# A second pair by quarters in each chunk, and the A11 products of h on GpSimd

## The edit

U1 and U3 are both of kind O now, U0 and U2 both of kind E; no unit of kind N is left. The six additions by quarters and the four sums of a pair's weights (pair_sums) come twice per chunk on VectorE. The two products that make A11 of h in an O unit move from VectorE's to GpSimd's program, one ahead of GpSimd's other two products, one behind them. The sums of the next group's weights move in U3 into the gaps between the additions by quarters; both halves of the sums of Wd stand at the end of U3; D0 has two groups' sums and pair_sums. Loads of odd groups come in pieces, counted by two semaphores.

```diff
--- before.py
+++ after.py
@@ -95,7 +95,7 @@
 
 
 def kind(unit):
-    return "D" if unit[0] == "D" else "EONN"[unit[3]]
+    return "D" if unit[0] == "D" else "EO"[unit[3] % 2]
 
 
 N_O, N_AF, N_PL, N_CB, N_HA = [0], [0], [0], [0], [0]
@@ -129,9 +129,14 @@
     return 4 * k + ADDS[kind(UNITS[k])].index(name) + 1
 
 
+def in_pieces(n):
+
+    return n % 2 == 1 and n > 1
+
+
 def gu_count(n):
 
-    return sum(1 for i in range(n % NGU, n + 1, NGU) if i % GPC != GPC - 1)
+    return sum(1 for i in range(n % NGU, n + 1, NGU) if not in_pieces(i))
 
 
 def qa(k, name):
@@ -215,10 +220,10 @@
 
     def load_gu_ahead(n):
         for c0, c1 in ((0, 1024), (2048, 4096)):
-            g.dma_start(m.gu_raw(n)[:, c0:c1], m.wgu_h[n % NG, :, c0:c1]).then_inc(m.s_gx, 16)
+            g.dma_start(m.gu_raw(n)[:, c0:c1], m.wgu_h[n % NG, :, c0:c1]).then_inc(m.s_gx[n // 2 % 2], 16)
 
     def load_gu_rest(n):
-        g.dma_start(m.gu_raw(n)[:, 1024:2048], m.wgu_h[n % NG, :, 1024:2048]).then_inc(m.s_gx, 16)
+        g.dma_start(m.gu_raw(n)[:, 1024:2048], m.wgu_h[n % NG, :, 1024:2048]).then_inc(m.s_gx[n // 2 % 2], 16)
 
     def load_wd(n):
         for r in (T3, B11, B22, B21):
@@ -253,20 +258,30 @@
 
                 g.wait_ge(m.s_pr, pr(k, "v"))
                 g.wait_ge(m.s_cl, 4 * (N_O[k] + 1))
-                load_gu_rest(n - 1 + NGU)
-                if chunk(unit):
+                if n - 1 + NGU < NP * NG:
+                    load_gu_rest(n - 1 + NGU)
+                if chunk(unit) and unit[3] == 1:
                     load_wd(chunk(unit))
+            def h_first(g01):
+                g.wait_ge(m.s_sl, sl(k, ("q0", "q1")[g01]))
+                g.wait_ge(m.s_q, qa(k, ("q21", "q12")[g01]))
+                g.tensor_tensor(m.H(A11, n - 1 + g01), m.q_x(g01, 0), m.q_x(g01, 1), op=ALU.mult).then_inc(m.s_ha, 1)
+
+            if kind(unit) == "O":
+                h_first(0)
             blocks = ((S3, "c21", 4, 5), (A22, "c22", 2, 3))
             for blk, name, tg, tu in blocks[::-1] if kind(unit) == "N" else blocks:
                 g.wait_ge(m.s_sl, sl(k, name))
                 g.wait_ge(m.s_c, ca(k, name + "_1"))
                 g.tensor_tensor(m.H(blk, n), m.t(tg), m.t(tu), op=ALU.mult).then_inc(m.s_pl, 1)
-            if kind(unit) == "E":
+            if kind(unit) == "O":
+                h_first(1)
+            if n + NGU < NP * NG:
                 g.wait_ge(m.s_pr, PR0[k + 1])
-                load_gu_ahead(n + NGU)
-            elif n + NGU < NP * NG:
-                g.wait_ge(m.s_pr, PR0[k + 1])
-                load_gu(n + NGU)
+                if kind(unit) == "E":
+                    load_gu_ahead(n + NGU)
+                else:
+                    load_gu(n + NGU)
             for f in SENDS.get(k, ()):
                 send(f)
         else:
@@ -533,19 +548,27 @@
     def x_s4(ps):
         v.tensor_tensor(m.X(S4, ps), m.X(A12, ps), m.X(S2, ps), op=ALU.subtract).then_inc(m.s_xs, 1)
 
-    def gu_sums(n):
+    def gu_sums_13(n):
 
         w = lambda r: m.gu_sb[:, n % NGU, 1024 * r:1024 * (r + 1)]
-        if n % GPC == GPC - 1:
-            v.wait_ge(m.s_gx, 48 * (n // GPC + 1))
+        if in_pieces(n):
+            v.wait_ge(m.s_gx[n // 2 % 2], 48 * ((n // 2 + 1) // 2))
         else:
             v.wait_ge(m.s_gu[n % NGU], 16 * gu_count(n))
         v.tensor_tensor(w(T1), w(T3), w(B11), op=ALU.subtract).then_inc(m.s_cg, 1)
         v.wait_ge(m.s_cg, 4 * n + 1)
         v.tensor_tensor(w(T3), w(B22), w(T3), op=ALU.subtract).then_inc(m.s_cg, 1)
+
+    def gu_sums_24(n):
+
+        w = lambda r: m.gu_sb[:, n % NGU, 1024 * r:1024 * (r + 1)]
         v.tensor_tensor(w(T2), w(B22), w(T1), op=ALU.subtract).then_inc(m.s_cg, 1)
         v.wait_ge(m.s_cg, 4 * n + 3)
         v.tensor_tensor(w(T4), w(B21), w(T2), op=ALU.subtract).then_inc(m.s_cg, 1)
+
+    def gu_sums(n):
+        gu_sums_13(n)
+        gu_sums_24(n)
 
     def wd_sums(n, half):
 
@@ -574,7 +597,7 @@
         v.tensor_tensor(m.XQ(S4, ps), qt(1, 0), m.XQ(S2, ps), op=ALU.subtract).then_inc(m.s_xq, 1)
 
     def pair_sums(n):
-        i = n // GPC
+        i = n // 2
         if i:
 
             v.wait_ge(m.s_pr, PR0[UNITS.index(("U", (n - 1) // NG, (n - 1) % NG // GPC, (n - 1) % GPC)) + 1])
@@ -632,13 +655,15 @@
                 else:
                     v.tensor_tensor(y, y, m.a(k, x), op=ALU.add).then_inc(m.s_af, 1)
 
-            n = GPC * (chunk(unit) + 1)
-            if unit[3] == 0 and n < NP * NG:
+            if unit[3] == 0:
+                n = GPC * (chunk(unit) + 1)
+                gu_sums(n + 1)
                 pair_sums(n)
                 gu_sums(n + 2)
         else:
             n = group(unit)
             lastc = chunk(unit) == NC - 1
+            ahead = unit[3] == GPC - 1 and n + 1 < NP * NG
             if k == 1:
                 for b in range(4):
                     v.wait_ge(m.s_sst[b], 16 * (NM // 4))
@@ -650,16 +675,14 @@
                     v.wait_ge(m.s_q, qa(k, after))
                 v.tensor_tensor(m.qn(*at), m.qn(*at), m.bank_q(bank), op=ALU.add).then_inc(m.s_q, 1)
 
-            def h_first(g01):
-                v.wait_ge(m.s_sl, sl(k, ("q0", "q1")[g01]))
-                if g01:
-                    v.wait_ge(m.s_q, qa(k, "q12"))
-                v.tensor_tensor(m.H(A11, n - 1 + g01), m.q_x(g01, 0), m.q_x(g01, 1), op=ALU.mult).then_inc(m.s_ha, 1)
-
             if kd == "O":
                 add_q("q11", (0, 0), 5, "v", sn(k, "p"))
                 add_q("t21", (0, 1), 4, "w2", sn(k, "p"))
+                if ahead:
+                    gu_sums_13(n + 1)
                 add_q("t22", (1, 1), 5, "g1", sn(k, "r1"))
+                if ahead:
+                    gu_sums_24(n + 1)
                 add_q("q22", (1, 1), 4, "w3", sn(k, "r1"), "t22")
                 add_q("q21", (0, 1), 5, "g2", sn(k, "r1"), "t21")
             if kd == "N":
@@ -674,16 +697,12 @@
                 add_tmp("c21", m.c, "p4", 0, 4)
                 add_tmp("c22", m.a, "p5", 0, 2)
                 add_tmp("c22", m.a, "p5", 1, 2)
-                if kd == "O":
-                    h_first(0)
                 add_tmp("c21", m.c, "p4", 1, 4)
                 if kd == "O":
                     add_q("q12", (1, 0), 4, "w4", sn(k, "r0"))
             v.wait_ge(m.s_sl, sl(k, "a"))
             v.wait_ge(m.s_pr, pr(k, "p6", 1))
             v.tensor_tensor(m.H(A12, n), m.t(1), m.a(k, 1), op=ALU.mult).then_inc(m.s_af, 1)
-            if kd == "O":
-                h_first(1)
             if k == K_END0:
                 x_s2(1)
                 x_s1(1)
@@ -714,12 +733,12 @@
             if n == 0:
                 pair_sums(0)
                 gu_sums(2)
-            elif unit[3] == 0:
-                gu_sums(n + 1)
-            if unit[3] in (1, 2) and n + 2 < NP * NG:
+            if unit[3] == 1:
                 gu_sums(n + 2)
-            if unit[3] >= 2 and not lastc:
-                wd_sums(chunk(unit), unit[3] - 2)
+                pair_sums(n + 1)
+            if unit[3] == GPC - 1 and not lastc:
+                wd_sums(chunk(unit), 0)
+                wd_sums(chunk(unit), 1)
         for f in SCALES.get(k, ()):
             scale(f, 0, D, f + 1)
 
@@ -1054,7 +1073,7 @@
         m.s_s, m.s_se = sem("s_s"), sem("s_se")
         m.s_sst = [sem(f"s_sst{i}") for i in range(4)]
         m.s_gu = [sem(f"s_gu{i}") for i in range(NGU)]
-        m.s_gx = sem("s_gx")
+        m.s_gx = [sem("s_gx0"), sem("s_gx1")]
         m.s_wd = [sem(f"s_wd{i}") for i in range(4)]
         m.s_xs, m.s_cg, m.s_cw = sem("s_xs"), sem("s_cg"), sem("s_cw")
         m.s_pr = sem("s_pr")
```

## What the kernel has to compute

```python
def expert_step(acc, w):
    wg, wu, wd = w
    h = jax.nn.silu(x @ wg) * (x @ wu)
    return (acc + h @ wd, None)

xn = _layernorm(x, axis=-1)
s = _L0_attn_ref(xn, L0_attn_input_weights, L0_attn_output_weight)
g = _silu(_L0_ffn_ref(xn, L0_ffn_Wg, L0_ffn_Wu, L0_ffn_Wd))   # 8 experts, 1024 -> 4096 -> 1024
x = x + s * g
```

## The kernel as it stood

| | before |
|---|---|
| time, median of 2 runs | 5272.18 us (5243.76 to 5300.59) |
| time of the profiled execution | 4833.52 us |
| span of its slowest core | 4832.2 us (all cores 4812.7 to 4832.2) |
| granted TensorE clock, by core | 0.996 to 0.998 |
| TensorE busy | 4774.0 us (99%) |
| VectorE busy | 3560.5 us (74%) |
| ScalarE busy | 2115.5 us (44%) |
| GpSimd busy | 1613.5 us (33%) |
| chain that ended last | TensorE 96%, DMA 2%, VectorE 1% |

### Its profile

One profiled execution on the slowest core, in us unless ns is written; L12 is line 12 of the kernel. 1 busy time (PEld: TensorE's weight loads), 2 busy tenths in 40 slices (PEclk: granted clock), 3 DMA queues, 4 the chain that ended last, 5 costly groups with the idle time before them and its releaser, 6 DMA issues.

```text
span 4832.2 us, 80934 instructions; the slowest of 8 cores (4812.7 to 4832.2 us)
## 1 busy us (share of the span) xinstructions
PE 4774.0 (99%) x23168; PEld 2257.0 (47%) x23168; DVE 3560.5 (74%) x5625; ACT 2115.5 (44%) x3584; POOL 1613.5 (33%) x1683
## 2 busy tenths in 40 slices
PE   8999999999999999999999999999999999999999
PEld 4444444444444444444444444444444444444444
DVE  4477777777777777777787777777777777777776
ACT  5444444434444444444444444444444444444443
POOL 0133333333333333333332333333333333333332
PEclk9999999999999999999999999999999999999999
DMA  6564654555654654654657544544544544544544
GB/s 142 122 94 79 105 92 79 104 91 82 103 92 81 99 93 81 105 93 76 102 109 137 93 86 84 96 86 81 99 87 78 99 88 77 99 88 77 99 88 100
DMA packets 103289, 455.05 MB, mean 94 GB/s; under 512 B 11616, under 2 KB 11616, under 8 KB 77664
## 3 DMA queue, kind: packets, MB, share of 16 engines
q0 software_dynamic: 94752, 414.75, 50.7%
q1 hardware_dynamic: 8112, 35.13, 2.3%
HBM read 839.91 MB, written 24.64 MB: 179 GB/s over the span
## 4 chain that ended last, share of the span: by engine, by line
PE 96%; DMA 2%; DVE 1%; issue 0%; ACT 0%; POOL 0%; DVEq 0%; ACTq 0%; POOLq 0%; SPq 0%
PE psum L880 89%; PE psum L865 4%; DMA gu_sb<-wgu 1%; PE psum L794 1%; PE psum L765 1%; DMA gu_sb<-x 1%; PE psum L895 0%; PE psum L780 0%; DVE g_sb L603 0%; PE psum L755 0%; DVE tmp L611 0%; POOL h_sb L263 0%; DVE wd_sb L555 0%; ACT g_sb L484 0%; DVE g_sb L731 0%
## 5 line engine op out<-in xcount | busy, mean ns | idle before, releaser
L880 PE MATMUL psum<-xnT,gu_sb 128*128 128x512 f16 x7168 | 1684.4, 379 | 0.0
L880 PE MATMUL psum<-wd_sb,h_sb 128*128 128x512 bf16 x7056 | 1533.2, 379 | 0.0
L880 PE MATMUL psum<-x_sums,gu_sb 128*128 128x512 f16 x6144 | 1454.7, 380 | 18.1 <-DVE tmp L611 18.1
L263 POOL TENSOR_TENSOR h_sb<-tmp 128x512 bf16<-128x512 f32 x512 | 639.0, 1262 | 2128.0 <-ACT tmp L459 1079.7
L611 DVE TENSOR_TENSOR tmp<-tmp,psum 128x512 f32<-128x512 f32 x1528 | 1021.2, 685 | 247.6 <-PE psum L880 234.8
L452 ACT ACTIVATE tmp<-psum 128x512 f32<-128x512 f32 x1528 | 907.1, 599 | 395.0 <-PE psum L880 387.8
L880 PEld LDWEIGHTS psum<-wd_sb,h_sb 128*128 128x128 bf16 x7056 | 690.4, 98 | 832.5
L880 PEld LDWEIGHTS psum<-xnT,gu_sb 128*128 128x128 bf16 x7168 | 701.9, 98 | 806.2 <-issue 2.9
L880 PEld LDWEIGHTS psum<-x_sums,gu_sb 128*128 128x128 bf16 x6144 | 601.2, 98 | 719.6 <-issue 26.1
L285 POOL TENSOR_TENSOR g_sb<-g_sb,tmp 128x512 f32<-128x512 f32 x488 | 604.2, 1266 | 794.1 <-DVE tmp L611 794.1
L421 ACT ACTIVATE psum<-psum 128x512 f32<-128x512 f32 x508 | 289.8, 582 | 760.1 <-PE psum L880 641.8
(11 more groups left out here) (99 smaller groups left out, 2859.7 us busy)
## 6 DMA issues: line engine op xcount, KB each, us to landing
gu_sb<-wgu POOLq DMA_DIRECT2D x192, 1024.0 KB, 9.3
wd_sb<-wd POOLq DMA_DIRECT2D x256, 512.0 KB, 11.5
gu_sb<-wgu POOLq DMA_DIRECT2D x128, 256.0 KB, 4.9
gu_sb<-wgu POOLq DMA_DIRECT2D x64, 512.0 KB, 6.8
gu_sb<-x SPq DMA_DIRECT2D x19, 512.0 KB, 4.8
s_spill<-h_sb SPq DMA_DIRECT2D x16, 512.0 KB, 2.8
xnT<-s_spill SPq DMA_DIRECT2D x16, 512.0 KB, 10.7
out<-x SPq DMA_DIRECT2D x15, 512.0 KB, 5.1
```

Source lines behind the costliest of these rows:

```text
L263: g.tensor_tensor(m.H(blk, n), m.t(tg), m.t(tu), op=ALU.mult).then_inc(m.s_pl, 1)
L880: inst = p.matmul(out, lhs, rhs, start=(start and kt == 0), stop=(kt == 3), skip_group_check=True)
```

## A guess before measuring

It took TensorE to bound the kernel. Per chunk 3.3 us of waits less 0.4 saved gave 2.9, by 64 about 185 us, of which it took about 150: 5420 us, range 5270 to 5510.

## Timing with the edit

Change in run time: +10.1%.

The changed kernel is slower: its time is 1.1011 times that of the kernel before (95% interval 1.0992 to 1.103), 5323 us against 4833.5. The median of all 11 timed runs of the changed kernel is 5576.81 us (5320.82 to 5856.56).

A forecast was written before the change was run, and what follows sets the result against it.

The forecast's parts named there:

- The sum: Per chunk: 3.3 us lost in TensorE's waits, 0.4 won in matmuls; plus 2.9 by 64, about 185 us.
- a pair by quarters saves TensorE 0.43 us: TensorE, each of 64 chunks: an E and O pair takes 23.8 us, an N pair 24.2; 27 us saved in all.
- Taking the late A11 product away saves about 1.4 us: VectorE behind the O unit: its blocks of h are done 3.9 us after the unit's end on TensorE, not 5.3.
- p6 waits 1.8 us in U2 and 1.5 in U0: E units behind U1 and U3: additions there at 10.4 and 10.1 us, p6 due at 8.6; TensorE waits 1.8 and 1.5.
- counted only 150 of its 185 us: Whole kernel: if TensorE was slower in the timed runs, VectorE's sums hide better and perhaps half of the waits remain.

## Afterwards

### Why the prediction was wrong

The prediction said 5420 us, range 5270 to 5510, which is 2.8% over the 5272 us given for before; the kernel became 10.1% slower. That the measured 5323 us lie inside the range is luck: the prediction's starting point was some 439 us above the 4833.5 us from which the 5323 have to be counted. Direction and mechanism held: VectorE's additions come too late for p6 of the E units behind O units. The sum fell short. The prediction had 2.9 us a chunk or 185 us, of which it counted 150; the runs have 6.6 us a chunk or 422 us, and some 70 us of lost clock on top.

The main cause of the measured outcome is the work that VectorE has left behind each O unit, set against an E unit whose p6 is due 8.6 us after its start. Behind U1 this work is the sums of a group and now of the second pair, and an N unit gave 10.4 us there; behind U3 an E unit followed before too, but now an O unit's blocks of h and both halves of the sums of Wd stand ahead of it (5.5 and 4.9 us where it was 2.8 and 2.5). With only these sums made an eighth as wide, the changed kernel fell from 5323 to 4965 us: 358 of the 490 us. With only the pair's sums moved to a gap in U2 it fell to 5234 us, and the wait of p6 there from 1.81 to 0.17 us. How much of it an N unit's later p6 would have hidden was not run.

Point by point (a wait costs 0.16 us more than the idle time that the trace has in brackets, and the costs below are with it):

- That a pair by quarters saves TensorE 0.43 us, 27 us over the kernel, follows from the counts of matmuls and was not contradicted; it is small beside the rest.
- "Taking the late A11 product away saves about 1.4 us", so that the h blocks are done 3.9 us behind the unit: this is the step that failed. They were done 5.5 us behind it (2035.9 to 2041.4 us). The product had taken 1.45 us only beside GpSimd, and 0.68 alone; with it gone, VectorE's 16-bit sums of two SBUF blocks stand there, and GpSimd's other products and the second A11 product hold them: 0.84 and 1.48 us where they take 0.42. With the products back on VectorE the sums ran at 0.41 us, and the total was the same (5.10 against 5.24 us from A12's product on).
- That p6 waits 1.8 us in U2 and 1.5 in U0: the trace has 1.97 and 2.46. The agreement in U2 is luck. p6 started 11.7 us behind the end of U1 and not 10.4, because of the late h blocks, in part made up by the pair's four sums, which took 1.7 us and not 2.4 (the row of 1.13 us before was itself held by GpSimd). But p2 had waited too and so moved the time at which p6 was due. In all U2 lost 3.0 us and U0 3.2.
- Waits that the sum had at nothing: p2 in both E units, 1.05 and 0.76 us, since ScalarE's copies wait for the second A11 product, which comes last in GpSimd's order; and p6 in D1, 0.79 us, since D0 now ends with two groups' sums and a pair's. Those of p2 cost less than they look, as VectorE would have been late for p6 without them: with the products on VectorE their brackets nearly went (0 and 0.37 us) and those of p6 grew to 2.69 and 2.20. That of D1 comes on top, some 51 us over the kernel.
- TensorE's clock was left out. The changed kernel has 94 us more busy time than the kernel before with 27 us less to do; with the waits' tails (an estimated 51 us) taken off, an estimated 70 us are the clock, 0.983 against 0.996. With the narrow sums 87 us of busy time went along with the waits, and the clock was back at 0.996 to 0.998; some 20 of the 87 are tails.
- The prediction counted only 150 of its 185 us, since the timed runs of before were 9% longer than the profiled one and the waits might be hidden in them. Counted from 4833.5 us, nothing was hidden.

The move to GpSimd by itself is not the cause. In the kernel before it costs 17 us. With the second pair and the narrow sums it costs 57 us. With the second pair in full it gains 90 us: the wait ahead of an E unit's p6 is broken into two shorter ones, and TensorE's busy time is 109 us shorter than with the products on VectorE. That the shorter waits are what keeps the clock up is argued from the rows told at the end, not from a run of its own.

### What to carry to other kernels

When a unit of work is made shorter for the engine that bounds the kernel, the other engine's deadlines in it come earlier as well; list what that engine has left from the unit before against the new deadline, and do it for every boundary of the cycle, not for the two that look worst. Moving an operation to GpSimd is no saving for VectorE if VectorE's next operations are 16-bit sums in SBUF that run beside it: compare the same instruction's duration with and without a neighbour in the trace before, the moved one's too. When one wait comes out as predicted, check that the times on both sides of it did. And once waits like the longest here (2 us and more) appear between matmuls, look at the clock as well as at the wait.

### What was not expected of the hardware

VectorE's sum of two bf16 blocks in SBUF (128x512) takes 0.42 us alone and up to 1.48 us beside one of GpSimd's products, and ends about when that product does: from 2037.51 to 2038.99, GpSimd's product from 2037.27 to 2038.71. A product of VectorE with one operand in PSUM (0.69 us at 2036.14, beside GpSimd at 2034.80 to 2037.30) was not held. The Trainium skill ("GPSIMD Engine Reference", section 1, Specifications) says that GpSimd's SBUF interfaces are shared with VectorE, with contention for VectorE's instructions in a two-port mode or with two SBUF inputs. The trace agrees: the held ones have two SBUF inputs, the one that ran through has one. That VectorE waits for the whole of GpSimd's instruction, rather than being slowed, is how these rows look; it was not isolated.

Fewer idle microseconds can cost more time. With the products on VectorE TensorE was idle 15 us less than in the changed kernel and the kernel took 94 us longer by its span, at a clock of 0.959 to 0.967. Its waits are fewer and longer. From 1000 to 4000 us, a row of eight wide matmuls right behind a wait of 2.4 to 3.1 us took longer than its usual 1.89 us in 59 of 69 cases there. In the changed kernel most waits for p6 are of 2.0 to 2.4 us, and 13 of 63 such rows were slow, as were 6 of 9 behind 2.4 to 3.1 us; behind waits under 2.0 us none of 112 was. The length of the single wait does not decide it: with the pair's sums moved to U2, 17 of 31 rows behind waits of 2.0 to 2.4 us were slow, and with the products on VectorE one behind 2.69 us was not. What else decides is open.
